# Causal masks of the row maxima on TensorE, and score masks issued behind the next operation's scores

**Profiler page.** One profiled execution on the slowest core, in us unless ns is written; L12 is line 12 of the kernel. 1 busy time (PEld: TensorE's weight loads), 2 busy tenths in 40 slices (PEclk: granted clock), 3 DMA queues, 4 the chain that ended last, 5 costly groups with the idle time before them and its releaser, 6 DMA issues.

```text
span 1067.6 us, 22660 instructions
## 1 busy us (share of the span) xinstructions
PE 1052.0 (99%) x8234; PEld 782.6 (73%) x8234; DVE 770.3 (72%) x1984; ACT 506.3 (47%) x920; POOL 132.2 (12%) x238
## 2 busy tenths in 40 slices
PE   9999999999999999999999999999999999999997
PEld 6787666666666666666658888878887888878886
DVE  6667789999999999999735556476554766555445
ACT  5231138888888888888664312323132231322221
POOL 2541330001000003013110010000100001000001
PEclk9999999999999999999999999999999999999999
DMA  6886565667644466555142000111001200001001
GB/s 241 263 277 182 151 208 132 151 165 182 143 83 82 91 153 156 95 122 122 22 159 80 20 1 1 60 63 37 1 7 54 88 11 0 1 1 40 0 0 40
DMA packets 60315, 98.25 MB, mean 92 GB/s; under 512 B 9536, under 2 KB 26432, under 8 KB 60224
## 3 DMA queue, kind: packets, MB, share of 16 engines
q1 hardware_dynamic: 60224, 97.02, 34.3%
HBM read 58.46 MB, written 38.01 MB: 90 GB/s over the span
## 4 chain that ended last, share of the span: by engine, by line
PE 92%; DVE 3%; DMA 2%; ACT 1%; issue 1%; POOL 1%; SPq 0%; POOLq 0%; DVEq 0%
PE psum L1348 54%; PE psum L1494 15%; PE psum L1457 12%; PE psum L1439 6%; PE psum L1469 3%; PE psum L1380 1%; DMA qk_parts<-rot_hi 1%; PE psum L1423 1%; PE psum L1601 1%; DMA k_st<-qk_parts 1%; DVE res L1252 1%; DMA x_raw<-xT 0%; ACT probs L900 0%; DVE psum L1063 0%; DVE x_lo L1015 0%
## 5 line engine op out<-in xcount | busy, mean ns | idle before, releaser
L900 ACT ACTIVATE probs<-psum 128x512 f32<-128x512 f32 x576 | 302.9, 598 | 68.0 <-PE psum L1469 32.7
L1063 DVE CUSTOM_DVE_ANT_0 psum<-psum,later 128x128 f32<-128x128 f32 (+3 forms) x512 | 234.1, 521 | 16.3 <-PE psum L1423 13.2
L1457 PE MATMUL psum<-q_st,k_st 50*128 50x512 f32 (+3 forms) x768 | 220.0, 388 | 2.0 <-ACT probs L900 1.1
L1439 PE MATMUL psum<-k_st,q_st 48*128 48x512 f32 (+1 forms) x720 | 201.1, 389 | 0.0
L1457 PEld LDWEIGHTS psum<-q_st,k_st 50*128 50x128 f32 x768 | 124.5, 186 | 76.3 <-ACT probs L900 71.5
L1494 PE MATMUL psum<-probs,v_pair 128*32 128x256 f32 (+1 forms) x2816 | 178.8, 348 | 0.4 <-DVE row_max L1065 0.4
L1065 DVE TENSOR_REDUCE row_max<-psum 128x1 f32<-128x512 f32 x240 | 147.4, 673 | 0.0
L1234 DVE TENSOR_TENSOR hid<-psum,hid 128x512 f32<-128x512 f32 x56 | 38.7, 690 | 149.9 <-PE psum L1348 149.8
L958 ACT ACTIVATE hid<-psum 128x512 f32<-128x512 f32 x56 | 33.5, 598 | 205.2 <-PE psum L1348 187.2
L1469 PE MATMUL psum<-hide_q,pick 64*128 64x64 bf16 (+1 forms) x1024 | 121.1, 210 | 0.0
L1439 PEld LDWEIGHTS psum<-k_st,q_st 48*128 48x128 f32 x720 | 110.3, 186 | 1.3 <-DVE row_max L1063 1.2
(11 more groups left out here) (134 smaller groups left out, 1636.5 us busy)
## 6 DMA issues: line engine op xcount, KB each, us to landing
qk_parts<-rot_hi SPq DMA_DIRECT2D x32, 512.0 KB, 5.2
q_st<-qk_parts SPq DMA_DIRECT2D x64, 192.0 KB, 5.2
k_st<-qk_parts SPq DMA_DIRECT2D x64, 192.0 KB, 5.7
qk_parts<-rot_lo SPq DMA_DIRECT2D x16, 512.0 KB, 5.8
attn_raw<-o_sb SPq DMA_DIRECT2D x64, 128.0 KB, 2.5
q_st<-m_turn SPq DMA_DIRECT2D x256, 2.0 KB
res<-x SPq DMA_DIRECT2D x4, 1024.0 KB, 6.1
recip<-sum_recip SPq DMA_DIRECT2D x16, 256.0 KB
```

What stands on the lines that cost most here:

```text
L900: nc.scalar.activation(probs[:, n, :], scores_bank(t, n) if isinstance(t, int) else st_ps[n % ST_RING], ACT.Exp, scale=SCALE)\
L1063: return nc.vector.tensor_tensor_reduce(src, src, later[:, BLK - w:], 1.0, 2 * MASKED, ALU.add, ALU.max, to)
L1439: mm = nc.tensor.matmul(to[:, at:at + w], q_st[s][rows, qb * P:(qb + 1) * P], k_st[s][rows, c * BLK:c * BLK + w], start=True, stop=True)
L1457: mm = nc.tensor.matmul(to[h], k_st[s][rows, kb * P:(kb + 1) * P], q_st[s][rows, q0 * P:(q0 + blocks) * P], start=True, stop=not cut)
```

**Timings so far.**

| before | |
|---|---|
| time, median of 3 runs (lowest to highest) | 1068.85 us (1068.37 to 1069.05) |
| time of the profiled execution, its span | 1069.68 us, 1067.6 us |
| TensorE (PE) busy | 1052.0 us, 99% |
| VectorE (DVE) busy | 770.3 us, 72% |
| ScalarE (ACT) busy | 506.3 us, 47% |
| chain that ended last: share of line 1348 (2,736 matmuls of the projections and the feed-forward part) | 54% |
| chain: values L1494, transposed scores L1457, scores for the maxima L1439, masks L1469 | 15%, 12%, 6%, 3% |

**Task.**

```python
scores = jnp.einsum('bqhd,bkhd->bhqk', xq, xk) * scale
causal = jnp.tril(jnp.ones((T, T), dtype=bool))
scores = jnp.where(causal[None, None], scores, NEG_INF)
probs = jax.nn.softmax(scores.astype(jnp.float32), axis=-1).astype(xq.dtype)
out = jnp.einsum('bhqk,bkhd->bqhd', probs, xv).reshape(B, T, C)
```

**Modification.** The maxima of three of nine banks of a head, (1,0) with (5,1), (6,1) with (0,0), and (2,0) with (4,1), get their masks from TensorE (`hide_keys`, two matmuls of 128 columns each), and VectorE reduces them without a mask; the bank of two 256-column halves in one instruction. The masks of the transposed scores now hide 64 columns each instead of 64 and 128. Both kinds are issued one operation later: behind the transposed scores of the next operation and ahead of its scores for the maxima, or at once where a group of values follows. The cut diff leaves out how GpSimd builds the mask tiles: `pick` holds two identities of 64 columns, and `hide` the triangles and full blocks of -1e30.

```diff
--- before.py
+++ after.py
@@ -68,12 +68,15 @@
 EVENTS = len(MAX_UNITS)
 
 
-MAX_BESIDE = (((3, 0),), ((1, 0), (5, 1)), ((4, 0),), ((5, 0),), ((0, 0), (6, 1)), ((7, 1),), ((2, 0), (4, 1)),
+MAX_BESIDE = (((3, 0),), ((1, 0), (5, 1)), ((4, 0),), ((5, 0),), ((6, 1), (0, 0)), ((7, 1),), ((2, 0), (4, 1)),
               ((7, 0),), ((6, 0),))
+
+EQUAL_UNITS = ((1, 0), (5, 1))
+TENSOR_MASKED = (EQUAL_UNITS, ((6, 1), (0, 0)), ((2, 0), (4, 1)))
 
 TURN_AT = 4
 FIRST_TURN_AT = 3
-MASKS_MADE = 3 + 1 + 2 * 4
+MASKS_MADE = 3 + 1 + 2 * (2 + 3)
 MAX_BANKS = 4
 
 
@@ -208,9 +211,13 @@
         neg_max = fixed("neg_max", [P, 2, QB])
         m_parts = fixed("m_parts", [P, 32], F32R)
         m_turn = [fixed(f"m_turn{r}", [P, 32]) for r in range(2)]
-        pick = fixed("pick", [P, 2, P], BF16)
+        pick = fixed("pick", [P, 2, HALF_P], BF16)
         later = fixed("later", [P, BLK], BF16)
-        hide_q = fixed("hide_q", [P, HALF_P + P], BF16)
+
+        hide = fixed("hide", [P, 5 * HALF_P], BF16)
+
+        later_keys = (hide[:, HALF_P:3 * HALF_P], hide[:, 0:2 * HALF_P])
+        sooner_queries = (hide[:, 3 * HALF_P:5 * HALF_P], hide[:, 2 * HALF_P:4 * HALF_P])
         SUMS = HEADS * SEQ // P
         sums = recip[0][:, 0:SUMS]
         TOP = 224 * 1024 - 64
@@ -1083,9 +1093,18 @@
                 src = max_ps[(done - taken_by(LEAD_STEPS)) % MAX_BANKS]
                 own = row_max[t % 2]
                 dve.wait_ge(max_scores, done + 1)
-                for k, (qb, c) in enumerate(MAX_BESIDE[n // 2]):
+                units = MAX_BESIDE[n // 2]
+                if units == EQUAL_UNITS and units in TENSOR_MASKED:
+                    places = row_max[t % 2][:].rearrange("p c h q -> p (c h q)")
+                    first, second = (c * 2 * QB + h * QB + qb for qb, c in units)
+                    nc.vector.tensor_reduce(places[:, first:second + 1:second - first],
+                                            src.rearrange("p (k n) -> p k n", k=2), AX.X, ALU.max)\
+                        .then_inc(max_taken, 1)
+                    return
+                for k, (qb, c) in enumerate(units):
                     at, w = max_columns(n // 2, k), max_width(qb, c)
-                    ins = maximum_of(src[:, at:at + w], w, c == qb // 4, own[:, c, h, qb:qb + 1])
+                    ins = maximum_of(src[:, at:at + w], w, c == qb // 4 and units not in TENSOR_MASKED,
+                                     own[:, c, h, qb:qb + 1])
                 ins.then_inc(max_taken, 1)
 
             for tb in range(NBLK - 2):
@@ -1435,17 +1454,30 @@
                     pe.wait_ge(max_taken, taken_by(t) + n + 1 - MAX_BANKS)
                 rows = slice(h * HALF_P, h * HALF_P + DATA)
                 (qb, c), at = MAX_BESIDE[n // 2][k], max_columns(n // 2, k)
-                w = max_width(qb, c)
+                w, masked = max_width(qb, c), MAX_BESIDE[n // 2] in TENSOR_MASKED
                 mm = nc.tensor.matmul(to[:, at:at + w], q_st[s][rows, qb * P:(qb + 1) * P],
-                                      k_st[s][rows, c * BLK:c * BLK + w], start=True, stop=True)
-                if at + w == BLK:
+                                      k_st[s][rows, c * BLK:c * BLK + w], start=k == 0 or not masked, stop=not masked)
+                if at + w == BLK and not masked:
                     mm.then_inc(max_scores, 1)
 
-            def st_scores_of(t, j, own, heads, maxima=False):
+            def hide_keys(t, n, half):
+
+                h, units = 1 - n % 2, MAX_BESIDE[n // 2]
+                to = max_ps[((t - LEAD_STEPS) * UNITS + n) % MAX_BANKS]
+                rows, end = slice(h * HALF_P, (h + 1) * HALF_P), max_width(*units[0])
+                w, at = BLK - end, BLK - end - P + half * HALF_P
+                both = to.rearrange("p (a n) -> p a n", n=w)[:, end // w - 1:end // w + 1, at:at + HALF_P]
+                mm = nc.tensor.matmul(both, sooner_queries[half][rows, :], pick[rows, :, :],
+                                      start=False, stop=half == 1)
+                if half == 1:
+                    mm.then_inc(max_scores, 1)
+
+            def st_scores_of(t, j, own, heads, masks=True):
 
                 s, unit = j % SLOTS, ST_UNITS[own]
+                cuts = [part for part, (kb, q0, _) in enumerate(unit) if kb == q0]
                 for part, (kb, q0, blocks) in enumerate(unit):
-                    at, cut, last = at_columns(unit, part), kb == q0, part == len(unit) - 1
+                    at, last = at_columns(unit, part), part == len(unit) - 1
                     to = {h: scores_bank(t, 2 * own + h)[:, at:at + blocks * P] for h in heads}
                     if part == 0:
 
@@ -1455,21 +1487,30 @@
                     for h in heads:
                         rows = slice(h * HALF_P, h * HALF_P + STACK)
                         mm = nc.tensor.matmul(to[h], k_st[s][rows, kb * P:(kb + 1) * P],
-                                              q_st[s][rows, q0 * P:(q0 + blocks) * P], start=True, stop=not cut)
-                        if last and not cut:
+                                              q_st[s][rows, q0 * P:(q0 + blocks) * P],
+                                              start=part == 0, stop=last and not cuts)
+                        if last and not cuts:
                             mm.then_inc(st_scores, 1)
-                    if maxima:
-                        for k in range(part, len(MAX_BESIDE[own]) if last else part + 1):
-                            max_scores_beside(t + 2, 2 * own + heads[0], k)
-                    if cut:
-                        for half, (cols, of) in enumerate(((slice(0, HALF_P), slice(0, HALF_P)),
-                                                           (slice(0, P), slice(HALF_P, HALF_P + P)))):
-                            for h in heads:
-                                rows = slice(h * HALF_P, (h + 1) * HALF_P)
-                                mm = nc.tensor.matmul(to[h][:, cols], pick[rows, half, :], hide_q[rows, of],
-                                                      start=False, stop=half == 1)
-                                if last and half == 1:
-                                    mm.then_inc(st_scores, 1)
+                if masks:
+                    masks_of(t, own, heads)
+
+            def masks_of(t, own, heads, maxima=False):
+
+                unit = ST_UNITS[own]
+                for half in range(2):
+                    for part, (kb, q0, _) in enumerate(unit):
+                        if kb != q0:
+                            continue
+                        at = at_columns(unit, part) + half * HALF_P
+                        for h in heads:
+                            rows = slice(h * HALF_P, (h + 1) * HALF_P)
+                            mm = nc.tensor.matmul(scores_bank(t, 2 * own + h)[:, at:at + HALF_P],
+                                                  later_keys[half][rows, :], pick[rows, 0, :],
+                                                  start=False, stop=half == 1)
+                            if half == 1:
+                                mm.then_inc(st_scores, 1)
+                    if maxima and MAX_BESIDE[own] in TENSOR_MASKED:
+                        hide_keys(t + 2, 2 * own + heads[0], half)
 
             def values(t, j, group):
 
@@ -1497,6 +1538,8 @@
                                     stop=(own, part) == LAST_OF[p])
                 mm.then_inc(pv_done, 1)
 
+            left = []
+
             def step(t, maxima=True, between=None):
 
                 if maxima:
@@ -1504,7 +1547,7 @@
                 before = t - 2
                 pe.wait_ge(m_in[before % SLOTS], before // SLOTS * 128 + 128)
                 n = group = 0
-                for what in ORDER:
+                for at, what in enumerate(ORDER):
                     if what == "x":
                         own, h = divmod(n, 2)
                         if t == LEAD_STEPS and n == 0:
@@ -1512,7 +1555,15 @@
                         if t == LEAD_STEPS and n == 2:
                             pe.wait_ge(max_taken, taken_by(LEAD_STEPS))
                         if maxima:
-                            st_scores_of(before, before, own, (h,), maxima=True)
+                            st_scores_of(before, before, own, (h,), masks=False)
+
+                            if left:
+                                masks_of(*left.pop(), maxima=True)
+                            for k in range(len(MAX_BESIDE[own])):
+                                max_scores_beside(t, n, k)
+                            left.append((before, own, (h,)))
+                            if ORDER[(at + 1) % len(ORDER)] != "x" or (t, n) == (STEPS - 1, UNITS - 1):
+                                masks_of(*left.pop(), maxima=True)
                         elif h == 0:
                             st_scores_of(before, before, own, (0, 1))
                             if between:
```

(13 more changed lines are left out.)

**Outcome.** Change in run time: +0.58%.

The kernel became slower: 1076.54 us (1074.89 to 1076.67, 5 runs) against 1069.04 us (5 runs) of the kernel before on the same chip, ratio 1.0058 with a 95% interval of 1.0046 to 1.0070 (the quotient of the two medians, 1.0070, is its upper end). The profiled execution took 1076.54 us, its span is 1074.6 us against 1067.6 us.

What follows compares the result with a forecast made beforehand. The prediction took TensorE and VectorE both as limits; TensorE's maxima masks, 0.5 to 1.2 us a step, less 0.3 saved, came to 6 to 30 us more, likeliest 14. It forecast 1083 us, range 1059 to 1102.

Steps and rivals of the forecast that it cites:

- the step shortens only if both do: Thirty attention steps with row maxima: TensorE and VectorE both limit the 12.13 us step, so both must get shorter.
- the 0.4 to 0.5 forecast: VectorE's gain a step: 0.3 us from the equal-halves bank with two heads, perhaps 0.1 to 0.2 from the other two.
- The step that failed: TensorE's maxima masks wait for the next operation's scores and hold up its maxima: 0.5 to 1.2 us more a step.
- The net of the 0.3 saved: TensorE's added time less the score masks' saving, put at 0.2 to 1.0 us a step, 6 to 30 us in all.
- 0.05 us an operation: TensorE's time for the added maxima masks themselves, in each of six operations a step.
- the wait that it put on top: TensorE, six operations a step: a 512-column matmul one after the other, about 0.2 us, less what was idle.
- The 64 columns less in each second score mask: TensorE's second score mask loses 64 of 128 columns, perhaps 0.02 us each, 0.3 us saved a step.
- the prediction's likeliest case of 14 us: TensorE's likeliest net addition over all thirty steps, within 6 to 30 us.
- The strongest way to the other side: Masks overlap fully in the row halves, TensorE keeps the saved columns, step falls 0.2 to 0.3 us; about 1061 us.

**Why the prediction was right in its direction and wrong in its size.**

The main cause of the slowdown is the twelve mask matmuls that each attention step got for the row maxima. TensorE set the step before and had no room for them: with them alone taken back to VectorE the kernel took 1066.97 us (ratio to the kernel before 0.9965) where the change takes 1076.54 (1.0058), and with them left out altogether, VectorE's plain reductions kept, 1067.11 (0.9965). They cost 0.36 us in each step (12.45 against 12.09 us), some 10 us in all.

The prediction began with both engines as the limit: "the step shortens only if both do". Half of that was right. VectorE's gain was worth nothing in a usual step as long as TensorE didn't get shorter. By its busy share between 240 and 480 us VectorE worked 12.12 us a step before (239.10 of 240, times 12.17) and 11.74 after (226.29 of 240, times 12.45), 0.38 less, about the 0.4 to 0.5 forecast; with the maxima masks left out the usual step was the same with this relief as without it. Only the four steps in which VectorE also takes reciprocals of the sums were held up by VectorE; the relief gives back 0.29 us in each of them. Before, such a step:

```profile
399.95 0.16 DVE L1058 TENSOR_TENSOR row_max<-row_max 128x8 f32<-128x8 f32 x1
...
411.36 0.54 DVE L1136 RECIPROCAL recip<-recip 128x64 f32<-128x64 f32 x1
...
412.41 0.16 DVE L1058 TENSOR_TENSOR row_max<-row_max 128x8 f32<-128x8 f32 x1
```

That is 12.46 us from one join of the maxima (L1058, one a step) to the next, against the usual 12.17. The other half was wrong: TensorE alone could shorten the step. With no maxima masks on TensorE and narrower score masks in their old place, VectorE's work being what it was, the step fell from 12.17 to 12.02 us. VectorE, busy for 239.10 us of 240, had 0.15 us a step to spare.

The step that failed is the size of the maxima masks, and the mechanism that gave it: "TensorE starts in order, so they wait for those scores, and the next maxima, which stood beside the scores, wait behind them". It made 0.5 to 1.2 us a step out of what measured 0.36. (The net of the 0.3 saved is 0.2 to 0.9 us a step, not 1.0.) In the trace after, operation 8 and the two behind it are one of the groups of three operations between products with the values. By the order in the code, the scores of operation 9 (L1489) are followed by the score masks (L1507) and the maxima masks (L1470) of operation 8, in turn, and only then by the maxima of operation 9 (L1458, 384 and 128 columns). The timeline of TensorE shows another order:

```profile
459.65 0.50 PE L1489 MATMUL psum<-q_st,k_st 50*128 50x512 f32 x1
459.65 0.50 PE L1458 MATMUL psum<-k_st,q_st 48*128 48x384 f32 x2
459.99 0.20 PE L1507 MATMUL psum<-pick,hide 64*128 64x64 bf16 x1
459.99 0.45 PE L1489 MATMUL psum<-q_st,k_st 50*128 50x512 f32 x1
460.03 0.19 PE L1507 MATMUL psum<-pick,hide 64*128 64x64 bf16 x1
460.06 0.42 PE L1458 MATMUL psum<-k_st,q_st 48*128 48x384 f32 x1
460.28 0.23 PE L1470 MATMUL psum<-pick,hide 64*128 64x128 bf16 x1
460.32 0.22 PE L1458 MATMUL psum<-k_st,q_st 48*128 48x128 f32 x1
460.35 0.22 PE L1470 MATMUL psum<-pick,hide 64*128 64x128 bf16 x1
```

The maxima of operation 9 start at 460.06, beside its scores (459.99), and the masks that stand ahead of them in the program only at 460.28, in the half of the rows in which those scores had started at 459.99. It is so in all 24 steps between 200 and 500 us. So nothing was held up, and another order of the matmuls confirms it. With all masks right behind their own maxima, where nothing could be held up, the three groups with maxima masks took 3.84 us together, against 3.74 in the change. There the maxima masks cost these groups 0.46 us a step (3.84 against 3.38 in the same order without them), in the later place 0.35 (3.74 against 3.39), so the later place made them cheaper.

What they cost in the change is mostly the passage of their columns. With half the columns, as many matmuls and loads, the step fell by 0.15 us. In each half of the rows that is six masks less 64 columns, 384 columns, or 0.39 ns each (the granted clock was at 1.00, the level of 2.4 GHz). All 768 columns come to 0.30 us by that rate, an estimate, of the 0.36; the rest was not separated. For the masks themselves the prediction had 0.05 us an operation, near the 0.06 measured (0.36 for six). What it had wrong is the wait that it put on top.

The 64 columns less in each second score mask were put at 0.3 us a step. The kernel that had them without maxima masks and without the later place measured 0.15 less (12.17 against 12.02 us), but there TensorE waited 0.11 us a step for VectorE, so that TensorE's own saving was about 0.25, an estimate. It can't all be put down to the columns. That kernel also issues the matmuls of operations 12 to 17 in another order, and two groups among them fall by 0.08 us each where three of the other four fall by 0.02 or 0.03. By the rate above, eight such masks in each half, 512 columns, would be 0.20. No run separates the two.

One term was missing in the sum: the later place of the score masks delays ScalarE. In the change operations 14 to 16 keep it until 453.87, and TensorE starts the scores that need that bank at 453.92. Moving the masks back behind their own operation took the group of operations 17, 0 and 1 from 1.29 to 1.13 us, the step from 12.45 to 12.37 and the kernel from ratio 1.0058 to 1.0025. Without maxima masks the same move took two groups from 1.20 and 1.23 to 1.13 us each, 0.17 together, of which the wait for VectorE left 0.07 in the step (12.09 to 12.02). For TensorE the sum as measured is thus about 0.36 for the maxima masks, plus 0.17 for the late score masks, less 0.25 for the narrower ones and their order: 0.28 us a step, where the prediction's likeliest case of 14 us has 0.47. The direction was in part luck: without the wait that was not there, the prediction's own numbers come to about nothing (0.3 for the passage of six operations' masks, less 0.3 saved), and the delay of ScalarE, which it lacked, is over half of the measured 0.28.

The strongest way to the other side was masks that overlap fully in the two halves of the rows, giving 1061 us. The halves do work side by side, as it said, but both were full and both got the same number of columns, so the added columns were added time. What a column in one half alone would cost, no run shows. The measured time lies in the range, 1059 to 1102 us, but the rise, 0.58% by the ratio, is less than half of the 1.3% that 1083 us would be.

The Trainium skill, page "TensorE: Matmul & The Clock Gate", section "Step-by-step: what each phase is for", says that matmuls stay in program order and only loads of weights are pulled ahead. The starts recorded here differ between the two halves of the rows (460.06 ahead of 460.28, against the program), and the measurement decides. The Trainium skill, page "TensorEngine Tiling (Array Packing)", section "Tiling Modes", says that tiles can load and multiply independently in parallel; with this the trace agrees, scores and maxima both starting at 459.65.

**What to carry to other kernels.**

Where two engines are both busy throughout, work moved from one to the other must be priced on the one that gets it: here 0.38 us of VectorE's time a step was bought with 0.36 us of TensorE's, and only the latter showed. When TensorE works in two halves of its rows, add up the columns of each half, masks included, and count what the order does to the readers of the banks. And split a change of several parts before judging it: narrower score masks in their old place, with the new order inside operations of two parts, made the kernel 0.38% faster (0.9962, interval 0.9951 to 0.9972), and this was hidden under the rest.

**What the runs showed of the hardware that was not expected.**

Matmuls of one half of the rows were recorded as started ahead of matmuls of the other half that stand before them in the program (460.06 against 460.28). And VectorE at 240.00 of 240 us busy was no sign that a relief of VectorE would help: with 231.83 of 240 the step was the same 12.09 us. The chain that ended last was no sign either. With the masks back on VectorE it ran through VectorE's maxima for 33% of the span, with the masks left out through TensorE instead, at the same step. Both engines stood near their limit: VectorE set the step at 12.02 us once TensorE needed less, and TensorE had set it at 12.17 before.
